# A graph network on one core: another order of loads, scans and copies behind the last chunk, and all count stores on one queue

**Trace summary.** How to read it: one execution, slowest core, us unless ns; L and a number is a source line. 1 busy time by engine, 2 the same in 40 slices (tenths; PEclk the granted TensorE clock), 3 DMA queues, 4 the chain that set the end, 5 groups by cost and what they waited for, 6 DMA issues and landing times.

```text
span 2632.8 us, 73674 instructions
## 1 busy us (share of the span) xinstructions
PE 2101.1 (80%) x15819; PEld 1686.7 (64%) x15819; DVE 1930.3 (73%) x5711; ACT 1343.1 (51%) x2995; POOL 1445.5 (55%) x1458
## 2 busy tenths in 40 slices
PE   3258888888888888888888888854499997989895
PEld 2147777777777777777777777753377774444443
DVE  4769999999999999999998777756777775020204
ACT  1048888888888888888887666610100002010101
POOL 4347777777777777777777777700188880000000
PEclk9579999999999999999999999965699998999897
DMA  3445455555555555555555444434277773434331
GB/s 70 53 95 137 129 134 132 131 135 130 131 128 134 128 132 134 130 137 131 131 130 131 116 113 116 114 89 67 75 223 224 224 202 147 159 147 159 142 153 38
DMA packets 395386, 344.09 MB, mean 131 GB/s; under 512 B 284796, under 2 KB 325184, under 8 KB 392639
## 3 DMA queue, kind: packets, MB, share of 16 engines
q1 hardware_dynamic: 252175, 233.47, 32.9%
q0 software_dynamic: 69056, 54.09, 9.1%
q10 hardware_dynamic: 74096, 55.77, 7.4%
HBM read 236.91 MB, written 105.21 MB: 130 GB/s over the span
## 4 chain that ended last, share of the span: by engine, by line
DVE 31%; PE 30%; issue 19%; DVEq 13%; DMA 3%; POOL 2%; ACT 1%; SPq 1%; ACTq 0%; POOLq 0%
PE bank L1087 12%; PE bank L970 7%; DVE bufR L1355 6%; DVE bufR L1367 4%; DVE bufR L1354 3%; DVEq L1530 3%; DVE qk L1332 3%; PE bank L958 3%; PE bank L960 2%; DVE bufP L1527 2%; DVEq L1355 2%; DVE bufA L1312 1%; DVE bufR L1362 1%; DVEq L1354 1%; POOL bufA L562 1%
## 5 line engine op out<-in xcount | busy, mean ns | idle before, releaser
L572 POOL DMA_INDIRECT xg<-in_x_dram,idx_slot x800 | 978.1, 1223 | 423.5 <-PE bank L940 269.5
L958 PE MATMUL bank<-W2c,bufA 128*125 128x192 f32 x1600 | 412.9, 341 | 25.5 <-DVE bufP L1317 24.0
L1355 DVE TENSOR_SCALAR bufR<-iota_pair,mark_mem 125x250 bf16<-125x250 f16 x1424 | 389.8, 316 | 0.0
L970 PE MATMUL bank<-bufR 125*125 125x250 bf16 x1424 | 230.3, 284 | 193.1 <-DVE bufR L1355 105.6
L614 POOL TENSOR_TENSOR bufA<-bufR,alpha_em 125x544 f32<-125x544 f32 x224 | 247.5, 1111 | 213.9 <-issue 185.4
L960 PE MATMUL bank<-Wlv,bufA 128*125 128x128 f32 x1600 | 360.2, 308 | 0.0
L958 PEld LDWEIGHTS bank<-W2c,bufA 128*125 128x125 f32 x1600 | 261.8, 197 | 70.9 <-issue 49.2
L970 PEld LDWEIGHTS bank<-bufR 125*125 125x125 bf16 x1424 | 148.4, 137 | 247.8 <-issue 141.8
L959 PEld LDWEIGHTS bank<-Wlk,bufA 128*125 128x125 f32 x1600 | 293.9, 196 | 0.0
L1053 PE MATMUL bank<-bufA 125*125 125x136 f32 x1792 | 259.6, 289 | 24.5 <-DVE bufP L1527 17.3
L959 PE MATMUL bank<-Wlk,bufA 128*125 128x64 f32 x1600 | 271.1, 252 | 0.0
(11 more groups left out here) (232 smaller groups left out, 3950.5 us busy)
## 6 DMA issues: line engine op xcount, KB each, us to landing
v_table<-bufP SPq DMA_DIRECT2D x200, 272.0 KB
bufR<-v_table SPq DMA_DIRECT2D x112, 272.0 KB, 3.0
bufR<-v_table ACTq DMA_DIRECT2D x112, 272.0 KB, 3.1
alpha_em<-adj SPq DMA_DIRECT2D x9, 3125.0 KB, 11.0
bufA<-adj SPq DMA_DIRECT2D x9, 3125.0 KB, 9.8
bufR<-local_dst SPq DMA_DIRECT2D x224, 125.0 KB
adj<-bufR SPq DMA_DIRECT2D x358, 62.5 KB
adj<-bufR ACTq DMA_DIRECT2D x356, 62.5 KB
```

Of the source, the lines that this page charges most:

```text
L572: pool.indirect_dma_start(xg[:, q * G + j, :], None, x, bass.IndirectOffsetOnAxis(ap=idx_slot[:, q, j:j + 1], axis=0)).then_inc(s_x_rows[q ...
L958: pe.matmul(pair_bank(j // 2)[:, j % 2, 0:DK + D], lhsT=hidT[:, q, e], rhs=W2c[:, :], start=True, stop=True)
L970: mm = pe.matmul(bank[4][0:P, t * PW:(t + 1) * PW], lhsT=ohl[:, k, t, j, :], rhs=ohp[:, k, t, j, :], start=(j == 0), stop=(j == JA - 1))
L1355: oh_pair = dve.tensor_scalar(ohp[:, k, t, j, :], iota_pair[0:P, :], pairA[:, bass.ds(2 * m + t, 1), j], None, ALU.is_equal)
```

**Starting point.**

| what | value |
|---|---|
| median of 3 runs | 2626.07 us (2624.59 to 2631.98) |
| the profiled execution, its own time | 2634.57 us |
| its span | 2632.8 us |
| mean granted TensorE clock | 0.919 of full |
| TensorE busy | 2101.1 us (80%) |
| VectorE busy | 1930.3 us (73%) |
| ScalarE busy | 1343.1 us (51%) |
| GpSimd busy | 1445.5 us (55%) |

**Reference program.**

```python
# attention: n nodes, e edges, H = 8 heads
q = (node_attr @ Wq).reshape(n, H, DQ // H)
k = _conv_per_edge(x[src], edge_attr, edge_sh, Wang_k, Wlin_k, W1k, b1k, W2k)
v = _conv_per_edge(x[src], edge_attr, edge_sh, Wang_v, Wlin_v, W1v, b1v, W2v)
alpha = einsum('ehq,qk,ehk->eh', q[dst], Wdot, k)
ealpha = exp(alpha - segment_max(alpha, dst)[dst])
attn = ealpha / segment_sum(ealpha, dst)[dst]
x = layernorm(x + segment_sum(attn[..., None] * v, dst).reshape(n, DV) @ Wout)
# aggregation, L = 3
for i in range(3):
    h = x + segment_sum(x[src], dst)
    h = relu(relu(h @ W1[i] + b1[i]) @ W2[i] + b2[i])
    x = gamma[i] * (h - mean(h)) * rsqrt(var(h) + eps) + beta[i]
```

**Modification.**

- Narrowed counts go to four buffers (`cnt_bf[r]`) and not two. All their stores are issued by the sync queue, which loads the four table positions of two pairs at once; ScalarE issues none.
- For the 24 steps behind the last chunk, 23 blocks of q are loaded during the last four slots, and the rows of destinations come by three broadcast loads once the last chunk's matmuls are done. The steps are unrolled, with one register load for four chunk numbers.
- The transposed scores use four banks and are copied by ScalarE alone; the forward scan is cut in five. The subtraction and the exponential are cut in six pieces and not four; the weights are copied back by ScalarE alone through three banks.
- GpSimd clears the accumulator; the first eight loads of the value ring are all issued by the sync queue.
- At the start the sync queue sends one store from each buffer and waits for them.

```diff
-    PIECES = [(0, 4), (4, 7), (7, 10), (10, 13)]
+    RELAID = [(0, 4), (4, 7), (7, 10), (10, 13)]
+    SCANNED = [(0, 4), (4, 7), (7, 10), (10, 12), (12, 13)]
+    PIECES = [(0, 1), (1, 4), (4, 7), (7, 10), (10, 12), (12, 13)]
...
-        DUMMY = 4
+        DUMMY = 8
...
-        away = bufP[0:P, 4900:5400].rearrange("p (t j c) -> p t j c", t=2, j=JA)
+        away = sb("away", [P, 2, JA, P], BF16)
+        q_tail = bufP[:, 9600 - (SB - NC - 1) * QP * DK:9600].rearrange("p (s c) -> p s c", c=QP * DK)
+        dl_tail = [bufA[:, 0:3000].bitcast(BF16).rearrange("p (s e) -> p s e", e=GE),
+                   bufR[:, 4500:6500].bitcast(BF16).rearrange("p (s e) -> p s e", e=GE)]
+        DL_TAIL = [(NC + 2, 4, 0, 0), (NC + 6, 8, 0, 4), (NC + 14, 8, 1, 0)]
...
-        cnt_bf_rows = bufR[:, 3500:4000].bitcast(BF16).rearrange("p (k t c) -> p k t c", k=2, t=2)
-        cnt_bf = cnt_bf_rows[0:P]
+        cnt_bf_rows = [a.rearrange("p (t c) -> p t c", t=2) for a in (bufR[:, 3500:3750].bitcast(BF16), bufR[:, 3750:4000].bitcast(BF16),
+                                                                      bufP[:, 4900:5400], bufP[:, 5400:5900])]
+        cnt_bf = [rows[0:P] for rows in cnt_bf_rows]
...
-        def two_pairs(g):
-            return [(2 * g, 0, g), (2 * g + 1, 1, g)]
+        def two_pairs(i, q):
+            g = 2 * i + q
+            return [(2 * g, 0, g, 2 * q, i), (2 * g + 1, 1, g, 2 * q + 1, i)]
 
         def one_pair(i, q):
-            return [(2 * i + q + TWO, q, i + TWO // 2)]
+            return [(2 * i + q + TWO, q, i + TWO // 2, q, i)]
+
+        def slot_ago(i, q):
+            return (i, 0) if q else (i - 1, 1)
+
+        def slot_on(i, q):
+            return (i + 1, 0) if q else (i, 1)
...
+            def put(w, t, table, rows, landed):
+                sp.dma_start(table[:, bass.ds(w, 1), :].rearrange("p o c -> p (o c)"), rows[:, t, :]).then_inc(landed, 16)
...
+            def puts(pairs):
+                w = windows_of(pairs[0][0], 2 * len(pairs))
+                for n, (m, k, seen, r, used) in enumerate(pairs):
+                    sp.wait_ge(s_narrowed, m + 3)
                     sp.sem_inc(s_pad, 1)
                     for t in range(2):
-                        put_rest(w[t], k, t)
+                        put(w[2 * n + t], t, adj, cnt_bf_rows[r], s_adj_st[r])
+                with sp.If(over_sp["reg"]):
+                    for n, (m, k, seen, r, used) in enumerate(pairs):
+                        sp.wait_ge(s_dropped, m + 1)
+                        sp.sem_inc(s_pad, 1)
+                        for t in range(2):
+                            put(w[2 * n + t], t, adj_res, cnt_res_rows[:, k], s_adj_res_st[k])
...
+            for r in range(4):
+                sp.dma_start(adj[:, NWA + 2 * r, :], cnt_bf_rows[r][:, 0, :]).then_inc(s_adj_st[r], 16)
             for k in range(2):
-                sp.dma_start(adj[:, NWA + 2 + k, :], cnt_bf_rows[:, k, 0, :]).then_inc(s_adj_st[k], 16)
-                sp.dma_start(adj_res[:, NWA + 2 + k, :], cnt_res_rows[:, k, 0, :]).then_inc(s_adj_res_st[k], 16)
+                sp.dma_start(adj_res[:, NWA + 2 * k, :], cnt_res_rows[:, k, 0, :]).then_inc(s_adj_res_st[k], 16)
+            for r in range(4):
+                sp.wait_ge(s_adj_st[r], 16)
+            for k in range(2):
+                sp.wait_ge(s_adj_res_st[k], 16)
...
-                for m, k, seen in pairs:
-                    if k == 0:
-                        puts(m, k)
+                if pairs:
+                    puts(pairs)
...
+            def tail_blocks(some):
+                for s in some:
+                    b = sp.value_load(walkB[0:1, 1, s:s + 1], min_val=0, max_val=NB - 1)
+                    sp.dma_start(q_tail[:, s - NC - 1, :], q_table[bass.ds(b, 1)][0]).then_inc(s_q_tail, 16)
+
             for i in (IT - 2, IT - 1):
                 slot(i, 0, one_pair(i - 1, 1))
+                tail_blocks(range(NC + 1 + 12 * (i - IT + 2), NC + 7 + 12 * (i - IT + 2)))
                 slot(i, 1, one_pair(i, 0))
+                tail_blocks(range(NC + 7 + 12 * (i - IT + 2), min(SB, NC + 13 + 12 * (i - IT + 2))))
             store(IT - 1, 1)
+            sp.wait_ge(s_edges, done(NC - 1))
+            rows_in_line = local_dst.rearrange("s e -> (s e)")
+            for n, (s, m, home, at) in enumerate(DL_TAIL):
+                sp.dma_start(dl_tail[home][:, at:at + m, :].rearrange("p s e -> p (s e)"),
+                             rows_in_line[s * GE:(s + m) * GE].partition_broadcast(128)).then_inc(s_dl_tail[n], 16)
+            for q in range(2):
+                sp.wait_ge(s_ohT, done(NC + q))
+                load_dl(SB // 2 - 1, q)
+            puts(one_pair(IT - 1, 1))
+            for r in range(4):
+                sp.wait_ge(s_adj_st[r], 32 * (IT if r < 2 else TWO // 2) + 16)
             for k in range(2):
-                sp.wait_ge(s_adj_st[k], 16 * NPAIR + 16)
                 sp.wait_ge(s_adj_res_st[k], 16)
             with sp.If(over_sp["reg"]):
                 for k in range(2):
                     sp.wait_ge(s_adj_res_st[k], 16 * NPAIR + 16)
                 sp.sem_inc(s_pad, 1)
             sp.sem_inc(s_afree, 1)
-            with sp.Fori(IT, SB // 2 - 1) as i:
-                for q in range(2):
-                    next_block(q, 2 * i + q)
-                    next_row(i, q, 2 * i + q)
-            sp.wait_ge(s_q_edges, one_ago(SB - 2))
-            load_q(SB - 1, 1)
...
-            with sp.Fori(0, SB // NV) as i:
+            for u in range(NV):
+                c = sp.value_load(walkB[0:1, 0, u:u + 1], min_val=0, max_val=NC - 1)
+                sp.dma_start(v_ring[:, u, :], v_table[bass.ds(c, 1)][0]).then_inc(s_values_ld[u], 16)
+            with sp.Fori(1, SB // NV) as i:
...
-            pool.wait_ge(s_eTc, CG - CG // 2)
-            pool.wait_ge(s_eTa, CG // 2)
+            pool.wait_ge(s_sub, len(PIECES))
+            pool.memset(acc, 0.0).then_inc(s_acc0, 1)
+            pool.wait_ge(s_eTa, CG)
...
+            def narrow(m, k, r, used):
                 act.wait_ge(s_taken, m + 3)
-                act.wait_ge(s_adj_st[k], 32 * seen + 16)
-                act.copy(cnt_bf[:, k, :, :], cnt[:, k, :, :]).then_inc(s_narrowed, 1)
+                act.wait_ge(s_adj_st[r], 32 * used + 16)
+                act.copy(cnt_bf[r][:, :, :], cnt[:, k, :, :]).then_inc(s_narrowed, 1)
...
-                for m, k, seen in pairs:
-                    if k == 1:
-                        puts(m, k)
...
-                act.wait_ge(s_alpha, NC + r + 1)
+                act.wait_ge(s_alpha, NC + 9 + r)
                 act.dma_start(not_last[r * H:(r + 1) * H, :], pens[2, r * CE:(r + 1) * CE].partition_broadcast(H)).then_inc(s_not_last, 16)
 
-            for k in range(1, CG, 2):
+            for k in range(CG):
                 act.wait_ge(s_alT, k + 1)
                 act.copy(al[:, k * GE:(k + 1) * GE].rearrange("c (p j) -> c j p", j=G),
-                         bank[1][:, 0:GE].rearrange("c (j p) -> c j p", j=G)).then_inc(s_ala, 1)
+                         bank[4 + k % 4][:, 0:GE].rearrange("c (j p) -> c j p", j=G)).then_inc(s_ala, 1)
 
             def weights(a, b):
                 for k in range(a, b):
-                    if k % 2 == 1:
-                        act.wait_ge(s_eT, k + 1)
-                        act.copy(by_row(alpha_em)[:, k], bank[5][0:P, :].rearrange("p (j r h) -> p j r h", j=G, r=CH)).then_inc(s_eTa, 1)
+                    act.wait_ge(s_eT, k + 1)
+                    act.copy(by_row(alpha_em)[:, k], bank[4 + k % 3][0:P, :].rearrange("p (j r h) -> p j r h", j=G, r=CH)).then_inc(s_eTa, 1)
...
-            with act.Fori(0, SB // NV) as i:
+            with act.Fori(1, SB // NV) as i:
...
-            def q_edges(i, k, s, o=bank[0]):
+            def q_products(k, s, block, o=bank[0]):
                 pe.wait_ge(s_ohT, done(s))
-                pe.wait_ge(s_q_now[k], 16 * i + 16)
                 for j in range(G):
                     for t in range(QP):
                         mm = pe.matmul(o[0:P, j * DK:(j + 1) * DK], lhsT=ohT[:, k, j * P:(j + 1) * P],
-                                       rhs=q_now[0:P, k, t * DK:(t + 1) * DK], start=(t == 0), stop=(t == QP - 1))
+                                       rhs=block[:, t * DK:(t + 1) * DK], start=(t == 0), stop=(t == QP - 1))
                 mm.then_inc(s_q_edges, 1)
+
+            def q_edges(i, k, s, o=bank[0]):
+                pe.wait_ge(s_q_now[k], 16 * i + 16)
+                q_products(k, s, q_now[0:P, k, :], o)
...
-            with pe.Fori(IT, SB // 2) as i:
-                for q in range(2):
-                    pe.wait_ge(s_qk, 2 * i + q - 1)
-                    q_edges(i, q, 2 * i + q, bank[1 - q])
+            pe.wait_ge(s_qk, NC - 1)
+            q_edges(IT, 0, NC, bank[1])
+            pe.wait_ge(s_q_tail, 16 * (SB - NC - 1))
+            for s in range(NC + 1, SB):
+                pe.wait_ge(s_qk, s - 1)
```

(156 more changed lines are left out.)

21 lines of the change are left out of this document (8 added, 13 removed).

**Estimate beforehand.** It took one dependent run of stages to bound the kernel's end and VectorE the chunk loop. Savings of 19, 11 and 8 us (38 us), less 2 us for the longer start, gave 2590 us, range 2566 to 2618.

**Outcome.** New time over old: 1.0186, so slower.

The changed kernel takes 2679.16 us (median of 4 runs, 2671.39 to 2679.84) where the kernel before, run beside it, takes 2628.85 us: the ratio is 1.0186, 95% interval 1.016 to 1.0212, so it is 1.9% slower. Its profiled execution took 2671.39 us, with a span of 2669.5 us.

The account below looks back on a forecast made before the run.

Parts of the forecast that it names:

- the longer start: Start of the kernel: 2 us given back for it, the only term set against the savings behind the loop.
- the loop is bound by VectorE: Chunk loop: VectorE is busy 666.75 of 700 us, so relieving ScalarE buys next to nothing there.
- strongest rival: Chunk loop: sync queue work about 7.5 us lengthens 156 two-pair slots by 0.4 us, 62 us lost, 2650 us; slower 0.07.
- The row of stores it went by: Sync queue in the chunk loop: two puts take it 0.95 us, the basis for its work per slot.
- The 24 score steps behind the last chunk: Behind the last chunk: blocks and rows loaded ahead, one register load for four steps; 19 us gained.
- The length of a step: Score steps behind the last chunk: 2.8 us each falls to 1.9 us, 46 us for all.
- what the 23 loads ahead give back: Last four slots: 23 more loads on the sync queue cost 3 us of the score steps' gain.
- The scan cut in five: After the last score: first long scan runs behind ScalarE's copies, ends about 1.5 us behind the last; 11 us gained.
- The weights: Last subtraction to the next stage's products: 12 us falls to 4 to 5 us, VectorE loses its copies; 8 us gained.

**Why the prediction was wrong.**

The forecast was 2590 us, a gain of 36 us. It was 2679 us, a loss of 50 us. The stretch behind the loop did gain, by 26 us; the loop lost 75 us.

**The main cause.** In the 155 slots that hold two pairs, the instructions that the sync queue carries out for one slot came to be longer than the slot. The kernel before took 7.88 us a slot, with the sync queue waiting 1.0 us in each; the changed kernel takes 8.37 us a slot, and its sync queue waits nowhere in 1100 us. On the chain of the work that ended last the sync queue's share went from 1% to 32%. Three runs show it. With the odd pairs' stores put back on the scalar queue, and nothing else, a slot took 7.89 us and the kernel 2604.8 us. With all count stores kept on the sync queue, but the store of the values moved off it, a slot took 7.93 us and the kernel 2606.0 us: it is the queue's total that counts, not which store is on it. The kernel before with nothing changed but that its sync queue issues all count stores took 9.44 us a slot and 2875.5 us, and the sync queue's share of that chain was 34%. The new buffers and the longer start have no part in it: the first of the three runs keeps both.

**The step that failed: the loop is bound by VectorE, so the moved stores were put at nothing.** The sum held only 2 us for the chunk loop's side, and those for the longer start; the sync queue's added work had no term in it. The forecast read that VectorE was busy 666.75 of 700 us and concluded that relieving ScalarE buys next to nothing. That half fits the runs: with only the one store of the values on ScalarE's queue, and not two count stores with their register load, the slot is 7.93 us, no shorter than before. What was left out of the sum is the receiving side. The page counts no DMA-issuing and register instructions as busy and gives the sync queue no row in its busy times, so its load has to be read from its timeline and its waits. The forecast had named the mechanism as its strongest rival: it put the sync queue's work at 7.5 us, the length of a slot, gave 0.4 us a slot and 2650 us for it, and called slower a 7 in 100 case. A slot was 7.88 us, and the work is 8.4 us; even the rival's time was 29 us too low. The row of stores it went by (two stores, 0.95 us) is only a part: in the changed kernel it is 1.7 us from the issue before to the first store with a load of two registers (1506.88 to 1508.54 in a slot with one pair) and 2.0 to 2.4 us with one of four, and most other issues of 0.35 us have 0.1 to 0.5 us ahead of them, that of a q block with its register load 1.0 to 1.4 us. Before the change the queue had 1.0 us to spare in a slot; that is gone and the slot is 0.48 us longer, so the change asked it for about 1.5 us more, where two stores alone are 0.95 us. Its waits before, 137.1 us in 1100 for ScalarE's counts, show how little room there was.

**The 24 score steps behind the last chunk, said to gain 19 us, gained 6.5 us.** The length of a step was right: from the second score step (1821.02) to the end of the last (1864.24) are 43.2 us for 23 steps, 1.88 us each, where 1.9 us were said; from there on no step waits for a load. Mis-sized was what the 23 loads ahead give back: 3 us were said, and another 12.5 us are missing. Timeline of the changed kernel's sync queue in the last slots:

```profile
1774.61 6.73 SPq L502 DMA_DIRECT2D bufP<-q_table  x6
...
1810.24 5.12 SPq L502 DMA_DIRECT2D bufP<-q_table  x5
1815.48 0.36 SPq L434 DMA_DIRECT2D v_table<-bufP  x1
1815.89 0.93 SPq L513 DMA_DIRECT2D bufA<-local_dst  x2
```

A load with its register costs 1.1 us, 24 us for all; the sync queue reaches the broadcast of the destinations (L513) 17.9 us behind the last product of values (1798.00), and that takes another 4.84 us to land. VectorE's first two steps wait for rows of destinations from that queue:

```profile
1812.12 0.35 DVE L1459 TENSOR_SCALAR bufR<-bufR,iota_col 125x500 bf16<-125x500 bf16 x1 [10.81 <-DMA bufR<-local_dst]
1820.76 0.35 DVE L1459 TENSOR_SCALAR bufR<-bufA,iota_col 125x500 bf16<-125x500 bf16 x1 [7.16 <-DMA bufA<-local_dst]
```

The stretch from the last product of values to the end of the last score was 72.8 us before and 66.2 us in the changed kernel. With the odd pairs' count stores put back on the scalar queue it was 61.1 us, and with half of the 23 loads on the scalar queue as well 52.8 us, a gain of 20.0 us on the kernel before, the size that was said. It is the same cause twice: a queue given more than it has room for. The Trainium skill, "DMA: Bandwidth & Descriptors", section "Issuing engines are not separate DMA queues", says that starting DMAs from several engines at once only saves the sequencer's time to start them, "which is usually small relative to the DMA itself". For one DMA the traces agree: a block of q takes about 0.35 us to issue and 1.7 us to land. But the issues and register loads of a slot come one after the other on their queue, and here they came to 8.4 us; taking one store of the values off that queue took 73 us off the kernel.

**The scan cut in five, said to gain 11 us, gained 9.9 us** (44.8 to 34.8 us from the last score to the end of the second scan). The chain of the changed kernel, start and length in us:

```profile
1866.70 3.84 ACT bufA L802 x4
1870.63 4.34 DVE bufR L1487
1874.99 3.35 DVE bufR L1487
1878.37 3.36 DVE bufR L1487
1881.75 2.31 DVE bufR L1487
1884.09 1.27 DVE bufR L1487
1885.38 13.71 DVE bufR L1488
```

The five pieces stand one behind the other, 14.73 us from the first to the end and not 13.71: once the first four copies were there, VectorE never waited for ScalarE. The 13 copies were done at 1878.65, and the scan ended 6.7 us behind them, where 1.5 us were said: the scan itself was the limit, and not the last copy. That the gain came out near the 11 us owes something to luck.

**The weights, said to gain 8 us, gained 7.0 us.** From the last subtraction to GpSimd's first product are 4.5 us, in the 4 to 5 us said. But there were 10.2 us before (1883.55 to 1893.71) and not 12: the row at 1895.89 that the forecast went by is not GpSimd's first product. That gives 5.7 us. The subtractions gained 1.3 us more: two copies of 0.68 us and a wait of 1.38 us went from between them, and cut in six pieces and not four they were busy 23.8 us and not 22.6.

So of 38 us behind the loop 26 came, and nearly all that is missing is missing from the score steps; in the loop, where the moved stores had no term, 75 us were lost.

**What to carry to other kernels.**

Before work is moved from one engine's queue to another, add up what the receiver does in a round, register loads and the time around each issue included, and hold it against the round; its waits say how much room it has, and an engine with 1.0 us of wait in a slot cannot take 1.5 us. A queue that does no arithmetic has no row among the busy times and can be the bottleneck all the same: where every engine gets less done in the same time and one has no waits left, that one sets the pace. When a long sequence of loads is moved ahead, put it where its queue has room, or share it between two.

**What the runs showed of the hardware.**

- A register load on the sync queue is dearer than the DMA issue that it serves. With four registers it took 2.0 us (1001.59 to 1003.59) and 1.6 us (1010.54 to 1012.13) in two rounds of the changed kernel, with one register 0.52 us (1777.01 to 1777.53), against 0.3 to 0.4 us for an issue. Where the kernel before issued all count stores from the sync queue, with two loads of two registers, the round was 9.52 us; with one load of four, in the changed kernel, 8.2 to 8.9 us. The Trainium skill, "DMA: Bandwidth & Descriptors", section "Latency and other measured facts", gives a floor of about 600 ns for such a load; the 0.52 us here are a little under it.
- TensorE's clock fell with the longer slots. In 200 to 900 us its mean granted clock was 0.98 of the upper level, 2.4 GHz, before, 0.94 in the changed kernel and 0.86 in the kernel with 9.44 us slots, and a matmul took 113.9, 119.7 and 129.8 ns of TensorE's busy time. In the last of these TensorE was busy 0.42, 0.24, 0.00 and 0.52 us of the four microseconds from 992 to 996; the granted clock then went to 0.50, the lower level of 1.2 GHz, until past 1002, and twelve matmuls that had taken 0.88 us (986.07) took 1.48 us (995.48). Whether the lower clock added to the time is not shown: the sync queue waited for nothing in that stretch.
